# A fused tower block (state-space tokens, attention, feed-forward): another order of TensorE's work in a step, and another drain

**Trace summary.** How to read it: one execution, slowest core, us unless ns; L and a number is a source line. 1 busy time by engine, 2 the same in 40 slices (tenths; PEclk the granted TensorE clock), 3 DMA queues, 4 the chain that set the end, 5 groups by cost and what they waited for, 6 DMA issues and landing times.

```text
span 529.4 us, 9904 instructions
## 1 busy us (share of the span) xinstructions
PE 436.9 (83%) x3458; PEld 302.8 (57%) x3458; DVE 380.9 (72%) x681; ACT 287.6 (54%) x443; POOL 238.6 (45%) x420
## 2 busy tenths in 40 slices
PE   1468998835578999999999999998999999889763
PEld 0368888823335656566665666566566656655432
DVE  6999999612666777787787868777787877766214
ACT  1398888711116556565554656645565564665540
POOL 6015555355363563644546364564736456322011
PEclk9869999986678999999999999999999999999999
DMA  7970000003213123141322214142240423310011
GB/s 221 216 140 1 0 0 0 0 0 76 37 39 76 36 85 68 50 95 33 88 60 78 67 52 95 43 95 55 65 95 23 96 49 89 62 58 22 23 40 41
DMA packets 34218, 32.69 MB, mean 62 GB/s; under 512 B 5440, under 2 KB 31488, under 8 KB 33920
## 3 DMA queue, kind: packets, MB, share of 16 engines
q1 hardware_dynamic: 34176, 32.14, 25.4%
HBM read 5.87 MB, written 8.39 MB: 27 GB/s over the span
## 4 chain that ended last, share of the span: by engine, by line
PE 61%; DVE 18%; ACT 7%; issue 5%; POOL 3%; SPq 2%; DMA 2%; DVEq 1%; POOLq 0%; ACTq 0%
PE rest_ps L473 11%; PE max_ps L442 10%; PE exp_ps L456 10%; PE rest_ps L494 6%; PE rest_ps L526 6%; DVE region L1055 5%; PE rest_ps L425 4%; DVE region L1047 4%; ACT arena L713 3%; PE rest_ps L535 3%; PE rest_ps L540 3%; PE rest_ps L517 2%; DVE neg_max L1094 2%; PE rest_ps L500 2%; PE rest_ps L489 1%
## 5 line engine op out<-in xcount | busy, mean ns | idle before, releaser
L1094 DVE TENSOR_REDUCE neg_max<-max_ps 128x4 f32<-128x1024 f32 x128 | 156.3, 1221 | 55.9 <-PE max_ps L442 54.7
L713 ACT ACTIVATE arena<-exp_ps 128x1024 f32<-128x1024 f32 x128 | 131.3, 1026 | 101.0 <-PE exp_ps L456 100.8
L442 PE MATMUL max_ps<-k_stack,region 96*128 96x256 bf16 x512 | 80.9, 282 | 14.3 <-DVE neg_max L1094 8.0
L456 PE MATMUL exp_ps<-region,k_stack 99*128 99x256 bf16 x512 | 77.8, 274 | 3.4 <-DMA region<-max_t 1.9
L473 PE MATMUL rest_ps<-arena,tokens 128*17 128x256 f32 x1024 | 67.7, 382 | 11.0 <-ACT arena L713 11.0
L442 PEld LDWEIGHTS max_ps<-k_stack,region 96*128 96x128 bf16 x512 | 46.5, 100 | 39.2 <-DVE neg_max L1094 20.0
L456 PEld LDWEIGHTS exp_ps<-region,k_stack 99*128 99x128 bf16 x512 | 47.3, 98 | 24.7 <-issue 6.8
L802 POOL TENSOR_TENSOR region<-region 128x448 f32<-128x448 f32 x32 | 35.8, 1142 | 53.6 <-DVE region L1047 53.6
L868 POOL TENSOR_TENSOR arena<-arena 128x512 bf16<-128x512 f32 x16 | 18.5, 1154 | 82.1 <-ACT arena L741 82.1
L494 PE MATMUL rest_ps<-wqkv_sb,h_feat 128*128 128x392 f32 x128 | 52.4, 537 | 0.1
L473 PEld LDWEIGHTS rest_ps<-arena,tokens 128*17 128x17 f32 x1024 | 23.4, 96 | 38.2 <-ACT arena L713 15.2
(11 more groups left out here) (164 smaller groups left out, 720.8 us busy)
## 6 DMA issues: line engine op xcount, KB each, us to landing
region<-arena SPq DMA_DIRECT2D x96, 128.0 KB, 3.4
x_keep<-arena SPq DMA_DIRECT2D x16, 256.0 KB, 2.3
out<-h_all SPq DMA_DIRECT2D x16, 256.0 KB, 2.1
k_stack<-arena SPq DMA_DIRECT2D x96, 32.0 KB, 3.0
h_all<-in_xh SPq DMA_DIRECT2D x1, 2048.0 KB, 13.8
h_all<-in_xh SPq DMA_DIRECT2D x2, 1024.0 KB, 20.7
arena<-region SPq DMA_DIRECT2D x2, 512.0 KB, 9.7
region<-max_t SPq DMA_DIRECT2D x48, 8.0 KB, 1.9
```

The costliest lines, as they stand in the source:

```text
L442: last = pe.matmul(max_ps[:, i, SEQ * t:SEQ * (t + 1)], q_stack[b % STACKS][0:STACK, n, P * t:P * (t + 1)], k_stack[b % STACKS][0:STACK, j ...
L456: last = pe.matmul(exp_ps[:, i, SEQ * t:SEQ * (t + 1)], k_stack[b % STACKS][0:KROWS, j, P * t:P * (t + 1)], q_stack[b % STACKS][0:KROWS, n ...
L713: act.activation(probs[g % 2][:, 2 * half:2 * half + 2, :], exp_ps[:], ACT.Exp, scale=SCALE) \
L1094: dve.tensor_reduce(neg_max[b % 2][:, :, :, g, c].rearrange("p t i -> p i t"), max_ps[:].rearrange("p i (t k) -> p i t k", t=TT), AX.X, AL ...
```

**Timings so far.**

| what | value |
|---|---|
| time, median of 3 runs | 532.84 us (531.03 to 535.1) |
| time of the profiled execution, and its span | 531.22 us, 529.4 us |
| busy: TensorE (PE), VectorE (DVE), ScalarE (ACT), GpSimd (POOL) | 436.9, 380.9, 287.6, 238.6 us |
| PE and DVE busy between 300 and 350 us | 46.66 and 39.42 of 50 us |
| PE and DVE busy between 515 and 520 us | 2.86 and 1.86 of 5 us |
| granted TensorE clock, 200 to 450 us and 490 to 520 us | 1.00 of full speed |

**Reference program.**

```python
h = tok_ref(..., x, 256)                       # 2 * Re(einsum(C*B, exp(log_dA * arange(256))))
h = h + attn_ref(layernorm(h), Wq, bq, Wk, bk, Wv, bv, Wo, bo)
h = h + ffn_ref(layernorm(h), Ws1, Ws2, W1, W2, Wr)

def ffn_ref(x, Ws1, Ws2, W1, W2, Wr):
    out_shared = sq_relu(xf @ Ws1) @ Ws2
    top_vals, top_idx = top_k(xf @ Wr, 2)
    prob = trunc(einsum('tk,tke->te', softmax(top_vals), one_hot(top_idx, 8)))
    y = einsum('tef,efd->ted', sq_relu(einsum('td,edf->tef', xf, W1)), W2)
    return out_shared + einsum('ted,te->td', y, prob)
```

**Modification.** In TensorE's step the t1 transposes and the seventh score product now come ahead of t6, and the second qkv product comes behind the last exp scores; `FILLS` and ScalarE's order follow. In step 16 (`s == CH`) TensorE runs 35 transposes of the identity into `max_ps`, whose result nobody reads. VectorE chooses the experts of batches 0 to 14 ahead of step 16 and of batch 15 within it, ahead of the take of `down`; the buffers for this move to columns of `arena` that nothing else uses then. GpSimd scales the router's logits before it computes `inv2`.

```diff
-FILLS = ("t4a", "t4b", "qa", "ka", "t5", "wo0", "wo1", "t6", "t1", "up", "qkv0", "down", "mt", "qkv1")
+FILLS = ("t4a", "t4b", "qa", "ka", "t5", "wo0", "wo1", "t1", "t6", "up", "qkv0", "down", "mt", "qkv1")
...
+            def idle(s, n):
+
+                if s == CH:
+                    for _ in range(n):
+                        pe.transpose(max_ps[:, 0, 0:P], ident[:], ident[:])
+
             def step(s):
                 pre, late, near, post = s + 3, s + 2, s + 1, s - 1
                 max_scores(near, 1)
+                if s == CH:
+                    pe.wait_ge(max_red, UNITS * CH)
                 values(post, 3)
                 exp_scores(s, 0)
                 max_scores(near, 2)
+                idle(s, 6)
                 fill("t4a", post)
                 fill("t4b", post)
                 exp_scores(s, 1)
                 max_scores(near, 3)
                 fill("qa", late)
                 fill("ka", late)
+                idle(s, 8)
                 fill("t5", post)
                 exp_scores(s, 2)
                 max_scores(near, 4)
                 values(s, 0)
+                idle(s, 5)
                 fill("wo0", post)
                 max_scores(near, 5)
                 exp_scores(s, 3)
                 fill("wo1", post)
+                fill("t1", pre)
+                max_scores(near, 6)
+                idle(s, 4)
                 fill("t6", post)
-                max_scores(near, 6)
-                fill("t1", pre)
                 exp_scores(s, 4)
                 values(s, 1)
+                idle(s, 5)
                 fill("up", post)
                 max_scores(near, 7)
                 exp_scores(s, 5)
                 fill("qkv0", pre)
+                idle(s, 7)
                 fill("down", post)
                 exp_scores(s, 6)
                 values(s, 2)
                 fill("mt", near)
                 max_scores(late, 0)
+                exp_scores(s, 7)
                 fill("qkv1", pre)
-                exp_scores(s, 7)
...
+                take("t1", pre)
                 take("t6", post)
-                take("t1", pre)
...
-            act.wait_ge(gaps, 1)
+            act.wait_ge(gaps, 2)
...
-                pool.tensor_tensor(inv2[:, b, :], var_eps[1][:], one_pow[:], ALU.pow).then_inc(rs2, 1)
                 pool.tensor_tensor(rstd2[:], var_eps[1][:], eps_pow[:], ALU.pow).then_inc(rs2, 1)
-                pool.wait_ge(rs2, 2 * b + 2)
+                pool.wait_ge(rs2, 2 * b + 1)
                 lg = h_all[:, b, :, D:DL]
                 pool.tensor_tensor(lg, lg, rstd2[:].rearrange("p (t o) -> p t o", o=1).to_broadcast([P, TT, NE]),
                                    ALU.mult).then_inc(scaled, 1)
+                pool.tensor_tensor(inv2[:, b, :], var_eps[1][:], one_pow[:], ALU.pow).then_inc(rs2, 1)
...
-                    dve.wait_ge(rs2, 2 * b + 1)
+                    dve.wait_ge(rs2, 2 * b + 2)
...
                 row_max(near, 6)
                 statistics(pre, 0, ("t1",), st1, ag1)
                 square(post)
+                if s == CH:
+                    choose(CH - 1, CH)
                 row_max(near, 7)
                 take("qkv0", pre)
                 take("down", post)
                 row_max(late, 0)
                 take("qkv1", pre)
 
+            def choose(b0, b1):
+
+                t0, t1 = b0 * TT, b1 * TT
+                dve.wait_ge(scaled, b1)
+                lg = h_all[:, b0:b1, :, D:DL].rearrange("p c t e -> p (c t) e")
+                spread_top = top1[:, t0:t1].rearrange("p (t o) -> p t o", o=1).to_broadcast([P, t1 - t0, NE])
+                link(dve.tensor_reduce(top1[:, t0:t1], lg, AX.X, ALU.max))
+                link(dve.tensor_tensor(is_top[:, t0:t1], lg, spread_top, ALU.is_equal))
+                link(dve.scalar_tensor_tensor(out=others[:, t0:t1], in0=is_top[:, t0:t1], scalar=-3.0e38, in1=lg,
+                                              op0=ALU.mult, op1=ALU.add))
+                link(dve.tensor_reduce(top2[:, t0:t1], others[:, t0:t1], AX.X, ALU.max))
+                dve.tensor_tensor(top2[:, t0:t1], top2[:, t0:t1], top1[:, t0:t1], ALU.subtract).then_inc(gaps, 1)
+                link(dve.tensor_reduce(n_top[:, t0:t1], is_top[:, t0:t1], AX.X, ALU.add))
+                link(dve.tensor_scalar(n_top[:, t0:t1], n_top[:, t0:t1], 1.0, None, ALU.is_equal))
+
+            put(dve.memset(any_gate[:, 1:2], 1.0))
             for s in STEPS:
+                if s == CH:
+                    choose(0, CH - 1)
                 step(s)
 
-
-
-            lg = h_all[:, :, :, D:DL].rearrange("p c t e -> p (c t) e")
             per_tile = lambda m: m.rearrange("p (t o) -> p t o", o=1).to_broadcast([P, tiles, NE])
-            dve.wait_ge(scaled, CH)
-            dve.wait_ge(filled["mt"], CH)
-            dve.wait_ge(filled["down"], CH)
-            put(dve.memset(any_gate[:, 1:2], 1.0))
-            link(dve.tensor_reduce(top1, lg, AX.X, ALU.max))
-            link(dve.tensor_tensor(is_top, lg, per_tile(top1), ALU.is_equal))
-            link(dve.scalar_tensor_tensor(out=others, in0=is_top, scalar=-3.0e38, in1=lg, op0=ALU.mult,
-                                          op1=ALU.add))
-            link(dve.tensor_reduce(top2, others, AX.X, ALU.max))
-            dve.tensor_tensor(top2, top2, top1, ALU.subtract).then_inc(gaps, 1)
-            link(dve.tensor_reduce(n_top, is_top, AX.X, ALU.add))
-            link(dve.tensor_scalar(n_top, n_top, 1.0, None, ALU.is_equal))
...
```

More of the change, by code:

```diff
@@ L178, in vit_block_kernel @@
         tiles = CH * TT
-        route = arena[:, 1024:1024 + 12 * tiles]
+        route = arena[:, 11008:11008 + 5 * tiles]
         top1, top2, n_top, exp_gap, gate = (route[:, tiles * k:tiles * (k + 1)] for k in range(5))
-        is_top = arena[:, 2048:2048 + tiles * NE].rearrange("p (t e) -> p t e", e=NE)
-        others = arena[:, 2304:2304 + tiles * NE].rearrange("p (t e) -> p t e", e=NE)
-        weight = arena[:, 2560:2560 + tiles * NE]
+        is_top = arena[:, 11168:11168 + tiles * NE].rearrange("p (t e) -> p t e", e=NE)
+        others = arena[:, 11424:11424 + tiles * NE].rearrange("p (t e) -> p t e", e=NE)
+        weight = arena[:, 11680:11680 + tiles * NE]
         w1_c = arena[:, 2816:2816 + 2 * FF].rearrange("p (k f) -> p k f", k=2)
```

**Outcome.** Faster: a run takes 3.7% less time than it did.

The changed kernel takes 513.26 us (median of 4 runs, 512.90 to 514.49); the kernel before took 533.07 us beside it (531.03 to 535.1). The ratio is 0.963, with a 95% interval of 0.959 to 0.967: 19.8 us less.

What follows compares the result with a forecast made beforehand. TensorE was taken to bound the steady steps, busy about 95%. Terms: 532.8 - 8.3 (t6 wait) - 4.3 (value-product wait) - 1.5 (drain) + 0.3 (transposes) = 519.0; stated 519.5 us, range 514 to 527.

Steps and rivals of the forecast that it cites:

- its two waits: In each steady step TensorE idles 0.62 us ahead of the h2 transposes and 0.68 us ahead of the last value product.
- the t6 term: Between wo1 and t6, t1 transposes and a score product fill the wait: 12 x 0.62 = 7.4 us, 8.3 us in all.
- The two partial steps: In the two steps that keep only the scores ahead of t6, some 0.4 us each is won.
- the share kept of the second wait: Ahead of the last value product, exp scores before the second qkv product keep 0.33 of 0.68 us: 4.3 us in 13 steps.
- The other fear: At the second max scores, the row of maxima brought by DMA is also nearly late; no separate size given.
- The rival: Squaring keeps 1.4 us, late maxima hold mt and next scores 1.3 us every step: near 534 us; within 1% 0.09, slower 0.03.
- The drain: Between last output add and gate, most choosing leaves the path, but the last output's store then ends last: 1.5 us won.
- 0.3 us for the transposes: In the drain, the idle transposes fit the gaps only nearly, so 0.3 us is lost.
- the 2.5 us: In the drain, 2.5 us of choosing lie between the last output add and the gate; most of it leaves the path.
- the clock was full in the drain: In the drain, TensorE's clock was said to be full already, where the idle transposes run; no gain was counted.

**Why the prediction was right in direction and too small.**

The main cause of the 19.8 us is that TensorE, which was busy for 94% of the time in the full steps, no longer stands before two places per step: ahead of the h2 transposes (t6), where it waited for VectorE's add of the wo1 product, and ahead of the last value product, where it waited for the eighth exponential. With both changes of order and the old drain the kernel took 515.24 us, 17.4 us below the 532.63 us of the kernel before beside it; a step fell from 22.95 to 21.51 us (from one pair of `mt` transposes to the next, called marks here).

- **That TensorE bounds the steps, and that its two waits are what can be won: right.** In the trace of the changed kernel both are gone from the full steps, TensorE is busy for 238.22 of 240 us there, and its work is no smaller than before. (The forecast called a step some 22 us; it was 22.95.)
- **The first step that failed was the size of the t6 term**, 12 steps of 0.62 us and two of 0.4, put down as 8.3 us (the terms make 8.2). With the t1 transposes and a score product ahead of t6, and nothing else changed, the kernel took 521.98 us, the full step fell by 0.83 us and the fourteen steps with a t6 wait to fill together by 11.1 us. The 0.62 us was the idle time in the trace, which begins when the last record ends. The cost of a wait is read from start to start: the product ahead of it took 1.67 us, and 0.89 us once work followed, which is 0.78 of the 0.83 us. The two partial steps were sized well, 0.44 and 0.43 us. The Trainium skill's "TensorE: Matmul & The Clock Gate", part 2, section "Step-by-step: what each phase is for", says that "The 128-cycle drain of one matmul overlaps the 128-cycle fill of the next"; the trace agrees in kind: the next work starts 0.17 us before the record of the product ahead ends, and with a wait that overlap is lost (1.67 - 0.89 - 0.62 = 0.16 us).
- **The step that failed as well was the share kept of the second wait**: 0.33 of 0.68 us, 4.3 us in 13 steps, since VectorE's later row maximum was to hold up the second scores. The wait was foreseen rightly, its size was not. With only the last exp scores ahead of the second qkv product the kernel took 529.46 us (6.4 us less in its trace from first to last mark), and nine of twelve full steps fell by 0.62 us. Ahead of the value product 0.73 us were won, more than the 0.68 us of idle time, and the second scores, which start 0.56 us behind the exp scores where it was 0.45 us, gave back 0.11 us and not 0.35 us. The forecast took VectorE's delay for the delay of the maximum. The take of the qkv product did come 0.45 us later, but the maximum behind it only 0.17 us, as VectorE had stood idle for 0.19 us there before.
- **The other fear, that the row of maxima comes late by DMA, was right but small**: with the earlier exp scores alone about 0.4 us in three full steps of twelve and 0.66 us in the thirteenth, in the whole change 0.9 us in one step. So of the forecast's 13 steps the thirteenth gained nothing there.
- **The rival, no gain because the squaring stays slow and late maxima hold up `mt` too, did not come.** The squaring of the hidden layer fell from 1.38 to 0.43 us, and the full steps are alike at 21.5 us but for the one with the DMA wait.
- **The drain was right, 1.5 us less 0.3 us for the transposes**, 1.2 us: the new drain alone took 1.4 us off its part of the trace. The reason held too. Most of the choosing is off the path, and the last store now ends last: at the end SyncE waits for it, where it waited for the count before. The count was read at 527.72 us of a span of 529.4 us before, and at 508.95 of 511.6 us in the changed kernel, so about 1 of the 2.5 us came back. The 0.3 us for the transposes was too much: the wait that goes with them costs 0.1 us, the transposes nothing that shows.
- **That the clock was full in the drain in any case: not safe.** Without the 35 transposes one profiled execution ran the wo, t6, up and down products of the last batch at half clock and lost some 4 us; its other executions took 510.34 to 512.11 us, less than the profiled 514.12 us. Three other traced kernels without transposes, the kernel before among them, kept the full clock there.

Together: 11.1 and 6.4 us for the two orders alone (18.5 us when made together) and 1.4 us for the drain are 18.9 to 19.9 us, and 19.8 us were measured. The parts are read from single traces and the 19.8 us from medians, so a difference of 1 us between them says nothing.

**What to carry to other kernels.**

Price a wait of TensorE from the start of the work ahead of it to the start of the work behind it, against the same work elsewhere with no wait behind it; here that made 0.78 us of an idle time of 0.62 and 0.73 us of one of 0.68. If the bounding engine has ready work further down its order, put it into the wait, and then check what that work's consumers do. A delay of a consumer costs what is left of it after its own idle time and the slack behind it: 0.45 us at VectorE's take became 0.17 us at the maximum and 0.11 us at the scores. Look for such a wait in the rows of the weight loads and in the distance between starts; the waits of the matmuls do not list it. When medians of parts do not add up to the whole, compare the granted clocks and the marks of a repeated step before inventing an interaction.

**What the hardware showed that was not expected.**

VectorE's squaring of the hidden layer (128x256, both inputs in SBUF) took 1.38 us in the full steps of the kernel before and 0.43 us in all steps of the changed one. Before, it began 0.17 us after an add of GpSimd, and ended 0.28 us after it (a timeline):

```profile
351.46 1.27 POOL L881 TENSOR_TENSOR h_all<-h_all,bo_sb 128x512 f32<-128x512 f32 x1
351.63 1.38 DVE L1154 TENSOR_TENSOR hid<-hid_relu 128x256 f32<-128x256 f32 x1 [1.17 <-ACT hid_relu L701]
```

In the changed kernel it begins ahead of that add:

```profile
341.87 0.43 DVE L1168 TENSOR_TENSOR hid<-hid_relu 128x256 f32<-128x256 f32 x1 [0.56 <-ACT hid_relu L715]
...
342.32 1.27 POOL L895 TENSOR_TENSOR h_all<-h_all,bo_sb 128x512 f32<-128x512 f32 x1
```

With the later t6 alone its median was 0.43 us, with the earlier exp scores alone 1.38 us: the later t6 does it, behind which the squaring begins ahead of that add. The Trainium skill's "SBUF — State Buffer", section "SBUF: two separate sides", says of a VectorE instruction with two SBUF inputs and a GpSimd instruction that reads SBUF that whichever starts first gets the shared ports for its whole instruction and the other blocks; the first trace agrees, with 1.38 us against 0.43, and in the second the two do not overlap. That the 0.95 us of VectorE brought time by itself is not shown, as VectorE had slack at that place; whether it is why the row of maxima was late in three full steps with the earlier exp scores alone and in one with both orders was not tested.

The second thing is TensorE's clock in the last two steps. Without the 35 transposes one traced execution had 2.44 us of work in the 5 us around the end of the last value product, and in the next 5 us the clock went to half (0.52; 1.2 of 2.4 GHz): the wo products took 3.87 us and not 2.03. The kernel before had 2.46 us of work in the same stretch and kept the full clock. In the profiled execution of the changed kernel the clock fell elsewhere, behind TensorE's waits for an exponential (1.11 us) and for the last row of maxima (0.79 us): between 477 and 479 us it was 0.50, and the eight t4 transposes took 1.92 us, where the kernel before took 1.04 us at the same place behind the same two waits. It was so with the later t6 alone too (1.91 us), and in the other six traces not. What decides it is open.
